# A block of cross-attention, latent attention and a quantised MLP on one core, rewritten so that six pairs of batches are in work at once

## The chip, the core and the metric

One core of one Trainium2 chip. The time is device time in microseconds (us) of one execution. Engines: PE (TensorE), DVE (VectorE), ACT (ScalarE), POOL (GpSimd), SP (SyncE, which here only issues DMAs).

## What is computed

There are 32 batches of 64 queries, each with a context of 1601 rows, width 256. Three sublayers follow one another, each on the layer norm of its input, and each is added to it:

```python
q, k_new, v_new = x @ wq.T, x @ wk.T, x @ wv.T          # cross attention
k, v = concat(ctx, k_new), concat(ctx, v_new)           # 1601 + 64 keys, no mask
x1 = x + softmax(q @ k.T / 16) @ v @ wo.T
c = x @ W_dkv.T                                         # latent attention, latent width 64
q, k, v = x @ W_q.T, c @ W_uk.T, c @ W_uv.T             # 16 heads of 16, causal over 64 keys
x2 = x1 + softmax(q @ k.T / 4) @ v @ W_o.T + b
gate, up = silu(qlinear(x, w_gate)), qlinear(x, w_up)   # width 1024
x3 = x2 + qlinear(gate * up, w_down)
# qlinear: activations rounded to 8 bits by their row's largest value, weights to -1, 0, 1
```

## The kernel before

Two batches, a *pair*, fill the 128 partitions: batch b of a pair has the half `half(b)` of 64. There are 16 pairs. All matmuls but those of the MLP are in f32, and the compiler makes two PE instructions of each. Where one batch has queries or keys of its own, the matmul has 64 output columns in the array (in the rows, `128*64`: 128 array rows by 64 array columns), and the matmuls of the two batches stand in turn, each on its half of the columns. Projections of both batches together are `128*128`.

What one pair needs, with the lines of the PE code:

- **Cross attention.** Turn of the normed input `xn1` (L290), queries and keys (L297), new values (L308); scores in four parts `cross_scores(i, n)` (L340, L349 for the new keys) into the four PSUM banks `S`, 3 parts of 512 keys and one of 65 + 64; the maximum on DVE in two parts (L661 over 1024, L665 over 641), exp on ACT in two parts (L976, L981); the 13 chunks of `prob` are turned (L363), copied to `prob_t` and multiplied with the context's rows (`cross_values`, L378); then output (turn L290, L308) and `x1`.
- **Latent attention.** `xn2` turned, latents (L401), queries (L297), keys (L412, 64 array rows), values (L417); keys are spread over the heads by a product with a 0/1 pattern (`spread_keys`: DVE L717 and POOL L1165, two instructions each). Scores of the 16 heads as two halves of 8 heads, each one bank: an identity matmul that lays down the causal mask (L422), then `q2_t` times the spread keys (L425). Maximum, shift (DVE) and exp (ACT) in halves, 8 turns (L435), and the values:

```python
for h in range(HP):                      # HP = 8 groups of two heads
    for b in range(2):
        mm = pe.matmul(O[half(b), h * HPW:(h + 1) * HPW], prob2_t[:, h, half(b)],
                       v_heads[:, b, h, :, :], start=True, stop=True)      # L445, 34 wide
```

- **MLP.** `xq` turned (L463), gate and up in halves of 512 (L471), tanh (ACT), products (DVE), largest value, rounding (ACT and DVE), `hq` turned (L486), down (L507), and `y_sb`.

**Order.** Each engine runs a list written by hand, `step(i, ...)`, with semaphores between the engines. In step i the cross attention of pair i, the latent attention and the MLP's first part of pair i-1, and the MLP's end of pair i-2 are interleaved; so three pairs are in work. Two steps at the end have no cross attention and code of their own (`step_last_latent`, `step_last_mlp`), in which the last rounding and the last copies are split in halves over ACT and DVE.

**Buffers.** The context of a pair (`ctx_t_sb`, 3.3 MB, and `rows_sb`, 3.1 MB) has one buffer each: SP issues the next pair's `ctx_t` when the last scores are done (wait on `scores_mm`), the next `rows` when `o1_mm` is. PSUM has fixed owners: S (4 banks), two T, O, M. The MLP's weights are loaded and made ternary in the first steps: sums on ACT (L1052), rounding on POOL (L1179), clipping on DVE (L835, L837), each a part of steps 0 and 1.

## Time and profile before

| | |
|---|---|
| median of 3 runs | 543.79 us (543.24 to 543.92) |
| profiled execution | 542.69 us, its span 540.9 us (1.8 us lie around the span) |
| busy | PE 499.6 us (92%), DVE 346.9 (64%), ACT 221.4 (41%), POOL 85.9 (16%) |
| granted clock, mean | 0.971 |
| one step in the middle | 30.77 us on PE |
| HBM read | 116.33 MB, 219 GB/s over the span |

A busy PE is not a PE at its peak, since its instructions overlap; what one stretch of work costs is read as the distance from its first instruction's start to the next stretch's. Some matmul records are missing from a trace.

### The profile page before, as it was taken

The page shows a single profiled execution, that of the slowest core. Times are in us where ns is not written, and L with a number is a line of the kernel's source. Part 1 is how long each engine was busy: PE and PEld are TensorE (multiplying, and loading weights), DVE is VectorE, ACT ScalarE, POOL GpSimd, SP SyncE. Part 2 cuts the span into 40 slices and gives each one's busy share as a digit, 9 for nine tenths or more (in the row PEclk, how much of TensorE's full clock was granted, in tenths as well). Part 3 has the DMA queues.
Part 4 walks back from the last instruction along what each step waited for, and adds up shares of the span by engine and source line. Part 5 has one row for each costly group of instructions (what it writes and reads, how often), then busy time and mean ns, then how long its engine had stood idle before and what let it go on. Part 6 is the DMA issues. An engine that isn't in the chain of part 4 may idle for free.

```text
span 540.9 us, 10041 instructions
## 1 busy us (share of the span) xinstructions
PE 499.6 (92%) x3733; PEld 305.3 (56%) x3764; DVE 346.9 (64%) x816; ACT 221.4 (41%) x505; POOL 85.9 (16%) x123
## 2 busy tenths in 40 slices
PE   5889799999999999999999999999999999999754
PEld 3465356656465666656465665656465665656332
DVE  1236767585766767586766767586666758575464
ACT  1237134453433445353443445353444445344131
POOL 1023221101112120112112120111212110110200
PEclk9999799999999999999999999999999999999686
DMA  8999966848486775838477684848577583830000
GB/s 283 359 378 385 312 221 208 290 119 312 129 288 234 243 284 165 310 122 293 164 253 273 230 279 146 305 125 289 205 243 284 188 308 121 299 128 11 0 11 10
DMA packets 62608, 119.09 MB, mean 220 GB/s; under 512 B 13792, under 2 KB 24544, under 8 KB 62176
## 3 DMA queue, kind: packets, MB, share of 16 engines
q1 hardware_dynamic: 62560, 118.45, 63.2%
q8 instruction: 30, 0.49, 0.4%
q14 instruction: 18, 0.15, 0.1%
HBM read 116.33 MB, written 2.10 MB: 219 GB/s over the span
## 4 chain that ended last, share of the span: by engine, by line
PE 53%; issue 25%; SPq 7%; DVE 7%; POOL 4%; DMA 3%; ACT 0%; POOLq 0%; DVEq 0%
PE S L340 15%; PE T L425 5%; PE O L378 5%; PE T L297 3%; POOL rstd L1144 3%; SPq L213 3%; PE M L308 3%; PE O L445 3%; PE T L363 3%; PE T L435 3%; PE M L507 3%; DMA last_sb<-in_ctx_last 3%; DVE xn L650 2%; PE S L471 2%; PE T L401 2%
## 5 line engine op out<-in xcount | busy, mean ns | idle before, releaser
L340 PE MATMUL S<-ctx_t_sb,qk_t 128*64 128x512 f32 (+1 forms) x512 | 97.5, 513 | 0.7 <-ACT qk_t L952 0.7
L378 PE MATMUL O<-rows_sb,prob_t 128*64 128x256 f32 x768 | 93.5, 385 | 0.1
L378 PEld LDWEIGHTS O<-rows_sb,prob_t 128*64 128x64 f32 x768 | 51.1, 136 | 28.0 <-issue 5.5
L340 PEld LDWEIGHTS S<-ctx_t_sb,qk_t 128*64 128x64 f32 x512 | 31.8, 138 | 54.3 <-issue 52.3
L1144 POOL TENSOR_TENSOR rstd<-var_eps,minus_half 128x1 f32<-128x1 f32 x48 | 26.4, 550 | 164.6 <-DVE var_eps L645 164.6
L1165 POOL TENSOR_TENSOR k_heads<-k_t,consts_sb 128x512 f32<-128x512 f32 x32 | 32.7, 1043 | 62.7 <-ACT k_t L1020 62.7
L1152 POOL TENSOR_SCALAR last_part<-last_sb,prob,rsum 128x256 f32<-128x256 f32 x16 | 8.9, 557 | 196.4 <-DVE rsum L683 171.0
L425 PE MATMUL T<-k_heads,q_t 128*64 128x512 f32 x128 | 35.4, 632 | 3.8 <-issue 3.8
L717 DVE TENSOR_TENSOR k_heads<-O,consts_sb 128x512 f32<-128x512 f32 x32 | 20.6, 686 | 21.5 <-PE O L412 21.5
L363 PE MATMUL T<-consts_sb,prob 128*128 128x128 f32 x208 | 32.4, 282 | 2.1 <-ACT prob L976 2.1
L1034 ACT ACTIVATE hidden<-hidden,qh 128x1024 f32<-128x1024 f32 x15 | 17.2, 1149 | 40.6 <-DVE qh L802 40.6
L725 DVE TENSOR_REDUCE smax<-T 128x8 f32<-128x512 f32 x32 | 22.0, 687 | 17.2 <-PE T L425 17.1
L650 DVE TENSOR_SCALAR xn<-x,mean_var,rstd 128x256 f32<-128x256 f32 x31 | 19.0, 614 | 20.6 <-POOL rstd L1144 20.6
L784 DVE SCALAR_TENSOR_TENSOR hidden<-gate_tanh,S 128x512 f32<-128x512 f32 x32 | 21.9, 683 | 13.9 <-ACT gate_tanh L1009 11.3
L363 PEld LDWEIGHTS T<-consts_sb,prob 128*128 128x128 f32 x208 | 23.9, 141 | 11.2 <-issue 6.5
L1000 ACT COPY prob_t<-T 128x512 f32<-128x512 f32 x16 | 9.4, 586 | 45.6 <-PE T L363 45.6
L988 ACT COPY mixed_sb<-O 64x256 f32<-64x256 f32 x32 | 11.8, 368 | 39.1 <-PE O L308 38.9
L1009 ACT ACTIVATE gate_tanh<-S,cg 128x512 f32<-128x512 f32 x32 | 22.0, 687 | 13.9 <-PE S L471 13.9
L661 DVE TENSOR_REDUCE max_part<-S 128x1 f32<-128x1024 f32 x16 | 19.4, 1214 | 10.8 <-PE S L340 10.8
L1044 ACT COPY hq_t<-O 128x1024 bf16<-128x1024 bf16 x14 | 14.2, 1012 | 29.6 <-PE O L486 29.6
L290 PE MATMUL T<-consts_sb,xn 128*128 128x128 f32 x64 | 13.9, 301 | 12.1 <-DVE xn L650 12.1
L790 DVE TENSOR_TENSOR hidden<-hidden,S 128x512 f32<-128x512 f32 x32 | 21.9, 686 | 1.0
(149 smaller groups left out, 917.6 us busy)
## 6 DMA issues: line engine op xcount, KB each, us to landing
ctx_t_sb<-in_ctx_t SPq DMA_DIRECT2D x96, 512.0 KB, 6.7
rows_sb<-in_ctx_rows SPq DMA_DIRECT2D x96, 512.0 KB, 6.4
ctx_t_sb<-in_ctx_t SPq DMA_DIRECT2D x32, 65.0 KB, 6.2
x_ln<-in_x SPq DMA_DIRECT2D x16, 128.0 KB, 6.5
mixed_sb<-in_ctx_tail SPq DMA_DIRECT2D x32, 64.0 KB, 7.7
last_sb<-in_ctx_last SPq DMA_DIRECT2D x32, 64.0 KB, 7.0
x_res<-in_x SPq DMA_DIRECT2D x16, 128.0 KB, 7.1
out<-y_sb SPq DMA_DIRECT2D x16, 128.0 KB, 6.4
```

The lines of the kernel that those rows point to most:

```text
L340: mm = pe.matmul(S[half(b), at:at + hi - lo], q_t[:, d, half(b)], ctx_t_sb[b][:, d, lo:hi], start=(d == 0), stop=(d == DC - 1))
L363: mm = pe.transpose(T[g % 2][:, (c % 4) * P:(c % 4 + 1) * P], prob[:, c * P:(c + 1) * P], ident)
L378: mm = pe.matmul(O[half(b), 0:D], prob_t[:, c, half(b)], rows, start=(c == 0), stop=(c == FULL), skip_group_check=True)
L425: mm = pe.matmul(T[e][half(b), :], q2_t[:, e, half(b)], k_heads[:, e, b, :, :], start=False, stop=True, skip_group_check=True)
L650: dve.tensor_scalar(dst[:], src[:], mean_var[n][:, 0:1], rstd[n][:], ALU.subtract, ALU.mult).then_inc(s[name], 1)
L717: ins = dve.tensor_tensor(k_heads[:, 0, b], src[:, b, :].unsqueeze(1).to_broadcast([P, NH, HALF]), head_rows.unsqueeze(2).to_broadcast([P, ...
L725: dve.tensor_reduce(smax[:, NH * e:NH * e + NH], T[e][:].rearrange("p (h k) -> p h k", k=HALF), AX.X, ALU.max).then_inc(s["smax_made"], 1)
L784: dve.scalar_tensor_tensor(out=hidden[:, n, :], in0=gate_tanh[:, n, :], scalar=1.0, in1=S[:, 2 * n * BANK:(2 * n + 1) * BANK], op0=ALU.add ...
L790: dve.tensor_tensor(hidden[:, n, :], hidden[:, n, :], S[:, (2 * n + 1) * BANK:(2 * n + 2) * BANK], ALU.mult).then_inc(s["hidden_made"], 1)
L1009: act.activation(gate_tanh[:, n, :], S[:, 2 * n * BANK:(2 * n + 1) * BANK], ACT.Tanh, scale=cg[:]).then_inc(s["tanh_made"], 1)
L1144: pool.tensor_tensor(rstd[n][:], var_eps[n][:], minus_half[:], ALU.pow)\
L1165: ins = pool.tensor_tensor(k_heads[:, 1, b], k2_t[:, HALF * b:HALF * b + HALF].unsqueeze(1).to_broadcast([P, NH, HALF]), head_rows.unsquee ...
```

## The change

The kernel is written anew; the mathematics and each pair's work are the same. Its parts:

1. **Six pairs in work.** Each engine has a step in which every stage of work stands once, each with a pair number of its own, and the same list runs from fill to end (`for t in range(-5, pairs + 1)` on PE). A stage whose pair does not exist is skipped. There is no code for the last pairs.
2. **Context double-buffered.** `ctx_t_sb`, `mixed_sb` and the rows' first 8 of 12 chunks have two buffers, the last 4 chunks (`rows_end_sb`) one. SP's list is written out with the few waits that are left.
3. **Latent attention in quarters.** Latents are made twice, one copy on each half of the partitions (`w_dkv` has 128 columns). Keys, values, scores and the product with the values then use 64 array rows by 64 array columns, four matmuls on the four quarters of the array, with two PSUM banks.
4. **Shared banks.** All eight banks are one tensor `PS`, and each is used by several stages in turn: banks 0 to 3 by the cross scores, and between them by gate, `xn2`, `xq`, down (0, 1), new values, turned probabilities (2), `o1`, x1, latent keys (3).
5. **Values end with the first chunks.** The product with the context's rows runs in the order values3 (the mixed chunk), values1 | all scores of the next pair | values2, values0, as one accumulation in bank 5.
6. **Changes of form.** One maximum and one exp over all 1665 columns; `spread` in one instruction per engine; one copy for the latent values instead of four; two DVE copies of turned probabilities and the latents' copy now on ACT; three small scale products (`ch`, `ch127`, `sd`) on POOL; the clipping of the weights in one piece in `quantise_gate_up`, and `w_down` loaded only after it.

```diff
-        ctx_t_sb = [sb(f"ctx_t_sb{b}", [P, DC, KV]) for b in range(2)]
+        ctx_t_sb = [[sb(f"ctx_t_sb{h}{b}", [P, DC, KV]) for b in range(2)] for h in range(2)]
...
             def latent_values(j):
-                for h in range(HP):
-                    if h % 4 == 0:
-                        after(pe, f"prob2_t_made{h // 4}", j + 1)
-                    for b in range(2):
-                        mm = pe.matmul(O[half(b), h * HPW:(h + 1) * HPW], prob2_t[:, h, half(b)],
-                                       v_heads[:, b, h, :, :], start=True, stop=True)
+                for h in range(HP):
+                    for b in range(2):
+                        for t in range(2):
+                            mm = pe.matmul(pv_banks(t)[half(b), h * HPW:(h + 1) * HPW], prob2_t[half(t), h, half(b)],
+                                           v_heads[p % 2][half(t), b, h, :], start=True, stop=True, skip_group_check=True)
...
             def latent_scores(i, e):
-                pe.matmul(T[e][:], ident16[:], hidden16[:], start=True, stop=False, skip_group_check=True)
-                for b in range(2):
-                    mm = pe.matmul(T[e][half(b), :], q2_t[:, e, half(b)], k_heads[:, e, b, :, :], ...)
+                for b in range(2):
+                    for r in range(2):
+                        pe.matmul(banks[r][half(b), :], ident16[half(r), half(r)], hidden16[half(r), :, :], ...)
+                for e in range(DC):
+                    for b in range(2):
+                        for r in range(2):
+                            mm = pe.matmul(banks[r][half(b), e * GH * HALF:(e + 1) * GH * HALF],
+                                           q2_t[half(r), e, half(b)], k_heads[half(r), e, b, :, :], ...)
...
-                dve.tensor_reduce(max_part[:, 0:1], S[:, 0:SPLIT], AX.X, ALU.max).then_inc(s["max_lo_made"], 1)
-                dve.tensor_reduce(max_part[:, 1:2], S[:, SPLIT:KEYS], AX.X, ALU.max)\
+                dve.tensor_reduce(max1[:], PS[:, 0:KEYS], AX.X, ALU.max).then_inc(s["max_made"], 1)
...
+            def step(t):                              # PE
+                up_0(t)
+                turn_prob2_1(t + 1)
+                turn_prob2_0(t + 1)
+                up_1(t)
+                turn_xn2(t + 2)
+                turn_prob2(t + 3)
+                turn_prob3(t + 3)
+                latent_values(t + 1)
+                latents(t + 2)
+                latent_queries(t + 2)
+                turn_o2(t + 1)
+                down(t - 1)
+                new_values(t + 4)
+                if t == -2:
+                    sum_gate_up(0)
+                latent_out(t + 1)
+                if t == -1:
+                    sum_down(0)
+                latent_keys_values(t + 2)
+                values3(t + 3)
+                values1(t + 3)
+                scores0(t + 4)
+                scores3(t + 4)
+                scores1(t + 4)
+                scores2(t + 4)
+                values2(t + 3)
+                values0(t + 3)
+                latent_scores(t + 2)
+                turn_xq(t + 1)                        # waits exp_done(t + 4)
+                turn_xn1(t + 5)
+                turn_o1(t + 3)
+                turn_prob0(t + 4)
+                gate_1(t + 1)
+                gate_0(t + 1)
+                cross_out(t + 3)
+                keys(t + 5)
+                turn_hq(t)
+                queries(t + 5)
+                turn_prob1(t + 4)
+            for t in range(-5, pairs + 1):
+                step(t)
```

What PE issues around the product with the context's rows, in the middle of the program. Before, rows of PE from the turn of `prob` to the first gate (x8 are 8 matmuls, two instructions each):

```order
L363 MATMUL T<-consts_sb,prob 128x128 x8
L290 MATMUL M<-consts_sb,o 128x128 x2
L378 MATMUL O<-rows_sb,prob_t 64x256 x8
L308 MATMUL M<-w_o_sb,o_t 128x256 x2
L363 MATMUL T<-consts_sb,prob 128x128 x4
L378 MATMUL O<-rows_sb,prob_t 64x256 x8
L363 MATMUL T<-consts_sb,prob 128x128
L378 MATMUL O<-rows_sb,prob_t 64x256 x8
L463 MATMUL M<-ident,xq 128x128 x2
L378 MATMUL O<-mixed_sb,prob_t 64x256 x2
L471 MATMUL S<-w_gate_q,xq_t 128x512 x2
```

Now, on PE from the latent keys and values (L552, L556) to the latent scores (L569, L574); L402 is the product with the context, L382 the scores:

```order
L552 MATMUL PS<-ckv_t,w_uk_sb 64x128 x4
L556 MATMUL PS<-w_uv_sb,ckv_t 64x128 x4
L402 MATMUL PS<-mixed_sb,prob_t 64x256 x2
L402 MATMUL PS<-rows_sb,prob_t 64x256 x8
L382 MATMUL PS<-ctx_t_sb,qk_t 64x512 x4
L382 MATMUL PS<-ctx_t_sb,qk_t 64x65 x4
L387 MATMUL PS<-qk_t 64x64 x4
L382 MATMUL PS<-ctx_t_sb,qk_t 64x512 x8
L402 MATMUL PS<-rows_end_sb,prob_t 64x256 x8
L402 MATMUL PS<-rows_sb,prob_t 64x256 x8
L569 MATMUL PS<-hidden,ident 64x512 x4
L574 MATMUL PS<-k_heads,q_t 64x256 x8
```

All matmuls with 64 array columns of the context now stand in one row; before, turns and projections of 128 columns stood between them.

Around the latent scores and the product with the latent values. Before, on PE, from the first scores of a step:

```order
L340 MATMUL S<-ctx_t_sb,qk_t 64x512 x8
L422 MATMUL T<-hidden,ident 128x512
L425 MATMUL T<-k_heads,q_t 64x512 x2
L422 MATMUL T<-hidden,ident 128x512
L425 MATMUL T<-k_heads,q_t 64x512 x2
L340 MATMUL S<-ctx_t_sb,qk_t 64x65 x4
L349 MATMUL S<-qk_t 64x64 x4
L486 MATMUL O<-ident,hq 128x128 x8
L340 MATMUL S<-ctx_t_sb,qk_t 64x512 x4
```

Now, on PE, from the turns of the latent probabilities (L408) to down (L654):

```order
L408 MATMUL PS<-consts_sb,prob 128x128 x8
L413 MATMUL PS<-w_up_q,xq_t 128x512 x2
L362 MATMUL PS<-consts_sb,xn 128x128 x2
L393 MATMUL PS<-consts_sb,prob 128x128 x5
L598 MATMUL PS<-v_heads,prob_t 64x17 x32
L536 MATMUL PS<-xn_t,w_dkv_sb 128x128 x2
L368 MATMUL PS<-xn_t,w_q_sb 128x128 x4
L362 MATMUL PS<-consts_sb,o 128x128 x2
L654 MATMUL PS<-w_down_q,hq_t 128x256 x8
```

The latent scores have left the middle of the cross scores; the product with the latent values has 32 matmuls of 17 columns where it had 16 of 34.

## Rows read from the trace of the kernel before

**Rows 1.** Stretches of the span: PE, PEld, DVE, ACT, POOL busy, clock, DMA share, GB/s.

```profile
0.00:54.00 54.00, 43.24 (x294) 25.92 (x296) 18.97 (x42) 21.30 (x44) 9.87 (x17) 1.00 1.00 352
54.00:76.00 22.00, 17.72 (x104) 11.72 (x105) 14.98 (x36) 5.71 (x16) 4.84 (x6) 0.84 0.97 327
76.00:475.95 399.95, 391.07 (x3030) 241.34 (x3055) 274.37 (x651) 173.53 (x403) 64.21 (x91) 1.00 0.66 230
500.70:540.90 40.20, 23.70 (x119) 13.17 (x120) 20.88 (x50) 10.06 (x20) 3.83 (x5) 0.69 0.02 7
```

**Rows 2.** PE in order of time, one step: start, duration, line, tiles, instructions.

```profile
260.59 3.65 PE L340 MATMUL S<-ctx_t_sb,qk_t 128*64 128x512 f32 x16
...
265.82 1.08 PE L425 MATMUL T<-k_heads,q_t 128*64 128x512 f32 x4
266.73 0.40 PE L340 MATMUL S<-ctx_t_sb,qk_t 128*64 128x65 f32 x8
...
270.65 0.60 PE L435 MATMUL T<-consts_sb,prob 128*128 128x128 f32 x4
271.08 0.60 PE L507 MATMUL M<-w_down_q,hq_t 128*128 128x256 bf16 x4
271.61 1.13 PE L445 MATMUL O<-v_heads,prob_t 128*64 128x34 f32 x32
272.67 1.09 PE L363 MATMUL T<-consts_sb,prob 128*128 128x128 f32 x8
...
273.93 1.95 PE L378 MATMUL O<-rows_sb,prob_t 128*64 128x256 f32 x16
275.81 1.13 PE L308 MATMUL M<-w_o_sb,o_t 128*128 128x256 f32 x4
276.77 0.60 PE L363 MATMUL T<-consts_sb,prob 128*128 128x128 f32 x4
277.30 1.95 PE L378 MATMUL O<-rows_sb,prob_t 128*64 128x256 f32 x16
...
283.87 1.03 PE L308 MATMUL O<-wo_sb,o_t 128*128 128x256 f32 x4
284.73 1.05 PE L297 MATMUL M<-xn_t,wq_sb 128*128 128x128 f32 x8
...
290.28 0.48 PE L412 MATMUL O<-ckv_t,w_uk_sb 64*128 64x128 f32 x2
...
291.35 3.65 PE L340 MATMUL S<-ctx_t_sb,qk_t 128*64 128x512 f32 x16
```

**Rows 3.** The same view, a window inside the first L378 block of 16.

```profile
274.20 1.47 PE L378 MATMUL O<-rows_sb,prob_t 128*64 128x256 f32 x12
```

**Rows 4.** Groups by line and form: busy us, mean ns, idle before.

```profile
L661 DVE TENSOR_REDUCE max_part<-S 128x1 f32<-128x1024 f32 x16 | 19.4, 1214 | 10.8 <-PE S L340 10.8
L665 DVE TENSOR_REDUCE max_part<-S 128x1 f32<-128x641 f32 x16 | 13.0, 816 | 1.0 <-PE S L340 1.0
L976 ACT ACTIVATE prob<-S,minus_max 128x1024 f32<-128x1024 f32 x16 | 17.8, 1114 | 0.0
L981 ACT ACTIVATE prob<-S,minus_max 128x641 f32<-128x641 f32 x16 | 12.6, 788 | 0.0
L1052 ACT ACTIVATE w_gate_q<-w_raw 128x2048 bf16<-128x2048 f32 x1 | 1.9, 1912 | 0.7 <-DMA w_raw<-in_w_up 0.7
L1179 POOL TENSOR_SCALAR w_raw<-w_raw,wrecip 128x2048 f32<-128x2048 f32 x3 | 5.9, 1973 | 14.0 <-DVE wrecip L824 14.0
```

**Rows 5.** PE in order of time, in the first steps; in brackets the idle time before.

```profile
18.31 1.13 PE L308 MATMUL O<-wv_sb,xn_t 128*128 128x256 f32 x4
...
62.76 0.39 PE L463 MATMUL M<-ident,xq 128*128 128x128 bf16 x2 [3.67 <-DVE xq L765]
```

**Rows 6.** All engines in order of time: the last pair's `x1`, and the last instruction.

```profile
500.29 0.42 DVE L698 TENSOR_TENSOR x<-O,x_res 128x256 f32<-128x256 f32 x1
...
538.29 0.48 DVE L814 SCALAR_TENSOR_TENSOR y_sb<-M,sd,x1b 128x256 f32<-128x256 f32 x1 [1.79 <-PE M L507]
```

More of the change, by code:

```diff
@@ L178, in after @@
-        def after(eng, name, value):
-            if not (isinstance(value, int) and value <= 0):
-                eng.wait_ge(s[name], value)
-        def x2_of(j):
-            return x1b if isinstance(j, int) and j == pairs - 1 else x2
-        def alone(eng):
-            eng.wait_ge(s["zeros_made"], 3)
-        def run(eng, step):
-            step(0, True, False, False, True)
-            step(1, True, True, False, True)
-            for i in range(2, pairs - 1):
-                step(i, True, True, True, True)
-            step(pairs - 1, True, True, True, False)
-            step(pairs, False, True, True, False)
-            step(pairs + 1, False, False, True, False)
+        PS = ctx.enter_context(nc.psum_tensor("PS", [P, 8 * BANK], F32))
@@ new lines, in _ @@
+            for p in range(3, pairs):
+                load_ctx0(p)
+                load_ctx1(p)
+                load_ctx3(p)
+                load_ctx2(p)
+                load_x_ln(p + 1)
+                load_last(p - 1)
+                load_x_res(p - 1)
+                store(p - 5)
+                load_rows0(p)
+                load_rows1(p)
+                load_rows2(p)
+                load_mixed(p)
+            load_last(pairs - 1)
+            load_x_res(pairs - 1)
+            store(pairs - 5)
@@ L282, in _ @@
+            store(pairs - 4)
+            store(pairs - 3)
+            store(pairs - 2)
+            store(pairs - 1)
+            for n in range(2):
+                sp.wait_ge(s[f"y_out{n}"], 16 * pairs // 2)
         @block.tensor
@@ L499, in down @@
-            def down(k, part, bank=M, last=False):
-                if last:
-                    after(pe, f"hq_half_t_made{part}", 1)
-                elif part == 0:
-                    after(pe, "hq_t_made", k + 1)
-                for c in range(part * IC // 2, (part + 1) * IC // 2):
-                    mm = pe.matmul(bank[:, 0:D], hq_t[:, c, :], w_down_q[:, c, :],
-                                   start=(c == 0), stop=(c == IC - 1), skip_group_check=True)
-                if part == 1:
-                    mm.then_inc(s["down_mm"], 1)
@@ L628, in _, with down @@
-            pe.wait_ge(s["consts_in"], 16)
-            cross_front_turn(0)
-            pe.wait_ge(s["cross_in"], 16 * 2)
-            cross_queries(0)
-            cross_keys(0)
-            pe.wait_ge(s["consts_made"], 2)
-            run(pe, step)
+            @each_pair
+            def down(p):
+                pe.wait_ge(s["ckv_made"], due(p + 3))
+                pe.wait_ge(s["hq_t_made"], due(p))
+                pe.wait_ge(s["gated1"], due(p + 1))
+                for c in range(IC):
+                    mm = pe.matmul(bank(1)[:, 0:D], hq_t[:, c, :], w_down_q[:, c, :], start=(c == 0), stop=(c == IC - 1))
+                mm.then_inc(s["down_mm"], 1)
@@ new lines, in sum_gate_up, with sum_down @@
+            @each_pair
+            def sum_gate_up(p):
+                if p == 0:
+                    pe.wait_ge(s["wabs01_made"], 1)
+                pe.wait_ge(s["zeros_made"], 2)
+                pe.matmul(bank(3)[:, 0:2], ones[:], wabs[:, 0:2], start=True, stop=True).then_inc(s["wsum01_mm"], 1)
+            @each_pair
+            def sum_down(p):
+                pe.wait_ge(s["q2_made"], due(p + 1))
+                pe.matmul(bank(7)[:, 2:3], ones[:], wabs[:, 2:3], start=True, stop=True).then_inc(s["wsum2_mm"], 1)
@@ L947, in _ @@
+            for t in range(-3, pairs + 3):
+                step(t)
         @block.scalar
         def _(act):
-            def copy_q_k(i):
-                after(act, "qk_mm", i + 1)
-                after(act, "scores_mm", i)
-                act.copy(qk_t[:], M[:]).then_inc(s["qk_made"], 1)
-            def copy_turned(i, mm, src, dst, done, used=None):
-                after(act, mm, i + 1)
-                if used is not None:
-                    after(act, used, i)
-                act.copy(dst[:], src).then_inc(s[done], 1)
@@ new lines, in _, with step @@
+            pool.wait_ge(s["zeros_made"], 2)
+            def step(t):
+                down_scale(t - 30)
+                if t == 30:
+                    round_down(0)
+                root3(t - 29)
+                weigh_last(t - 27)
+                spread_keys_hi(t - 28)
+                add_bias(t - 28)
+                root1(t - 25)
+                root2(t - 27)
+                hidden_factor(t - 29)
+                if t == 27:
+                    round_gate_up(0)
+            for t in range(25, pairs + 30):
+                step(t)
```

1623 lines of the change are left out of this document (822 added, 801 removed).

## Prediction, made before the changed kernel ran

> **What bounds the kernel now.** I read the stretches of the span first. From 76 to 476 us PE is busy 391.07 of 399.95 us at full clock, while DVE is busy 274 and the DMA engines 66% [rows 1]. These are 13 steps, so a step is 30.77 us, and PE is its bound: the same stretch of scores starts at 260.59 and at 291.35 [rows 2]. DVE works 21.1 us in a step, and HBM could give more than it does (352 GB/s in the first 54 us against 230) [rows 1]. So three things count: what a step costs PE, how long until steps are full, and what follows the last full one. Before, that was 76.0 us ahead of step 2, 13 steps of 30.77, 24.7 us for step 15 up to its `x1`, and a tail of 40.2 us [rows 1, 6]. In the tail PE is busy 23.7 us at a clock of 0.69: a chain of one pair, not work.
>
> **What a step costs PE.** The distances between starts say more than durations. Four instructions of L308 take 0.86 us among other 128-column work (283.87 to 284.73), and 0.96 behind a block of 64 columns (275.81 to 276.77). Four turns take 0.43 (270.65 to 271.08), and 0.53 ahead of such a block (276.77 to 277.30). The block itself, 16 instructions of L378, takes 1.88 us (273.93 to 275.81) [rows 2], while inside it 12 instructions last 1.47 with a last one of about 0.38, so a pair of instructions on the two column halves takes 1.09 / 5 = 0.218, and 8 pairs 1.74 [rows 3]. Going into the 64-column form and out again thus costs 0.10 + 0.10 + 0.14 = 0.34 us, 0.17 a change of form. In the order before I count 21 changes of form in a step (ten blocks of 64 columns, and keys and values with 64 array rows); in the new one 6: into and out of latent values, into latent keys and values, to values3, to the latent scores, and out. That is 15 x 0.17 = 2.5 us less.
>
> *Latent scores.* Two pairs of 512 columns take 0.91 us with one change of form (265.82 to 266.73) [rows 2], so 0.43 a pair; four of them and two mask matmuls of about 0.21 (an estimate: half of a pair, being bf16) are 2.1 us. Now 16 instructions of 256 columns go to four quarters of the array. That two column halves run at once is shown (0.218 for two); that two row halves do too, no row shows. If they do, four fours of 0.22 and one of masks are 1.1 us: 1.0 less. If not, nothing is gained. The nearest row is that of the column halves, so I take 1.0.
>
> *Latent keys and values.* 1.07 us (290.28 to 291.35) [rows 2], some 0.86 without changes of form; now four fours of 128 columns, 0.12 each: 0.35 less, or nothing if rows don't overlap. I take 0.35.
>
> *Latent values.* 32 instructions take 1.06 us (271.61 to 272.67) [rows 2], some 0.94 without changes, 0.059 a pair, though each is only 34 wide; the 65-wide ones of L340, 4 pairs in 0.40 us with the last one's 0.22 [rows 2], need no more. So here the width does not count, and halving it to 17 gains nothing, while the instructions double to 64. Between 0 more (a four costs what a pair did) and 0.95 more (every two cost 0.059) I take 0.45, the middle, as no row is nearer to one. The Trainium skill, "TensorEngine Tiling (Array Packing)", Instruction Overhead, speaks against this edit: each matmul has some 60 cycles of overhead, and one shouldn't take the tiling factor from a dimension that is already small. By that, as an estimate from its figure at 2.4 GHz, 64 instructions are 1.6 us, 0.2 us a step over what I take.
>
> *Waits.* PE stands idle 8.9 us in the 13 steps [rows 1]; part is missing records, so I count 0.3 a step as wait that goes. As to new ones, the tightest is the maximum and exp over all columns, in which banks 0 to 3 are closed to PE. By slope of the two widths [rows 4] the maximum is 1.88 us and the exp 1.66; with the negation, the sum's read-out and four hand-overs some 4.3 to 4.5. Behind it PE has values2, values0 (1.74 each) and the latent scores (1.1 + 0.2): 4.8 us, before `turn_xq` waits for `exp_done`. I followed the other waits round one step with the durations of the same operations: `turn_xn1`, `gate_1`, `cross_out` and values3 (which waits for `x2_made`) come out within 0.3 us of ready. The copies that move to ACT leave it at some 15 us a step, DVE has 19, POOL 5: none is a bound. I add 0.3 for such waits. Transfers: 7.2 MB a pair in 27 us is 267 GB/s, under 352; the next context is asked for some 19 us before it is used and takes 12. Double-buffering costs nothing, and gains nothing in full steps, since no scores wait for it now.
>
> Step: 30.77 - 2.5 - 1.0 - 0.35 + 0.45 - 0.3 + 0.3 = 27.4 us.
>
> **Until steps are full.** The first scores end at 18.3 (there new values start) [rows 5]; now new values are ahead of them, still at half clock: 19.2. Maximum and exp: PE goes on at 23.6. Steps -4 and -3 hold one and two pairs' cross attention, but the second's scores wait for their context: 12.5 MB have to come, 35.5 us at 352 GB/s [rows 1], and the rate is lower at first: 37. They end at 39.2; values2, values0 3.5, exp_done at 43.6, then 4.0 of PE work: step -3 ends at 47.6. Step -2: 3.2 us of work, then PE waits in `sum_gate_up` for the sum of weights: 17.9 MB by 51, then two sums with read-out (1.91 + 0.19 each) [rows 4] until 55, scaling until 56. Then keys and values, values, scores(2) 8.9, and 3.5 + 1.3 + 4.0 to the step's end: 73.7; such idle times (4 us at 19 and at 51) lower the clock, as 3.67 us at 59 did [rows 1, 5], +3: 76.7. Rounding on POOL (two of 1.97) [rows 4] and clipping on DVE follow, so `w_down` and everything behind it on SP is asked for at 64: scores(3) get their context by 86, needed at 90. Step -1 is nearly full: 24.8. Step 0 starts at 101.5.
>
> **The rest.** Eleven full steps of 27.4: 402.9. In step 11 the last scores end 16.8 us in, at 419.7. From there to the last `x1` is one more step with no scores but the same waits, 27.9: 447.6. The tail was 40.2 [rows 6]. Its chain is the same, but the uniform order has the work of pair 14 in front of it, and nothing is split in halves: rounding, `hq_t` copy and gate add about 2.3, the other pair's work 1. With 43.5 the span is 491.1. Around it lie 1.8 us, as in the profiled execution of 542.69, which itself is 1.1 below the median of 543.79: **493 us**, 0.907 of before.
>
> As a sum: 16 x 27.1 of work is 434; 59 are idle or cold, where before it was about 53. The gain is the step (16 x 3.4 = 54 us), not the deeper interleaving, which just doesn't lose it.
>
> **Rivals.**
> - *The hand-overs don't fit* (0.2). Each of the tight ones is computed to 0.1 to 0.3 us, and an in-order PE adds each miss. One more us a step: 493 + 12 = 505. For it: in steps before, waits were covered by wide margins. Against: DVE and ACT have a third of their time free.
> - *The array's row halves don't overlap* (0.1). Latent scores +1.0, keys and values +0.35, values +0.5 a step, 1.85 x 15 = 28: 521. For it speaks only that no row shows it. With latent values alone so, +0.5 x 15: 500, inside the likeliest's range. (By the overhead that the Trainium skill's page on tiling gives, above, the time would be 496.)
> - *Fill or end are longer* (0.07): the wait on `wquant01_made` holds SP's whole list. If it came 8 us later (clipping queued behind the maximum of pair 2 on DVE), scores(3) wait for context: +8 to +20, so 501 to 513.
> - *Slower than before* (0.04). Banks 0 to 3 as a ring: gate, `xq`, `o1`, turned probabilities, down and latent keys all have to be out before the next scores, and nothing of them may start before exp. If DVE reached the maximum late, all would shift. Between `latent_out` and the scores' end DVE has 5.6 us of work in 7.8 us of time. The time passes 544 if a step is over 31.8, so if DVE is 6.6 us late: that is against all rows I have.
> - *No change* (0.01): the same at 4.4 us a step lost.
>
> The likeliest has 0.58, 484 to 501. Bounds of the unknown costs: latent values 0 to +0.95, half a us of waits, 3 us of cold clock. Range with the first rival and part of the third: **482 to 512**. A measurement of this kernel tells 0.2%, 1.1 us. Faster 0.95, same 0.01, slower 0.04.
>
> **What would show it.** Right: in the middle the scores of one pair and the next start 27.4 us apart; four instructions of the latent scores start within some 0.03 us and fours are 0.22 apart; L598 takes 1.4 us and PE waits before `turn_xq` under 0.3; the first full step starts near 101; the last `x1` lies 43 us before the end. Wrong: DVE or ACT as releaser of several PE waits in each step, fours 0.43 apart, idle DMA with PE waiting for `ctx_t` after 70 us, or a clock under 1 in full steps.

## The result, and the profile after

| | kernel before | changed kernel |
|---|---|---|
| median | 543.51 us (540.51 to 543.92) | **488.12 us** (487.25 to 488.95) |
| ratio | | 0.8991, 95% interval 0.8955 to 0.9027 |
| profiled execution | 542.69 us, span 540.9 | 488.22 us, span 486.1 |

Forecast were 493 us and a range of 482 to 512. In the stretches of the span the columns are the same as in [rows 1]; the stretches are pairs 0 and 1 alone, step -2, step -1, the eleven full steps, and what lies behind the last `x1`:

```profile
0.00:54.00 54.00, 38.85 (x242) 24.67 (x243) 9.74 (x24) 14.39 (x29) 3.16 (x12) 0.94 0.96 335
54.00:79.90 25.90, 20.28 (x166) 12.24 (x165) 13.84 (x24) 10.32 (x18) 9.75 (x7) 0.87 0.74 264
79.90:105.96 26.06, 24.97 (x270) 17.74 (x270) 12.88 (x34) 12.47 (x27) 4.00 (x8) 1.00 1.01 345
105.96:399.82 293.86, 293.16 (x3146) 216.48 (x3155) 202.94 (x454) 142.40 (x287) 60.17 (x103) 1.00 0.79 269
441.39:486.10 44.71, 26.05 (x290) 17.53 (x289) 29.35 (x67) 17.36 (x28) 7.10 (x14) 0.79 0.04 13
```

In the full steps PE is busy 293.16 of 293.86 us, against 391.07 of 399.95 in [rows 1]; the view of waits shows none on PE between 110 and 400 us. DVE falls from 274 us in 13 steps (21.1 a step) to 203 in 11 (18.4). The fourth row shows what a step now is, the work of PE and nothing else; the second and the last show where the rest lies.

This is one step on PE in order of time, as in [rows 2]; what counts is the distance between starts:

```profile
281.86 1.92 PE L402 MATMUL PS<-rows_end_sb,prob_t 128*64 128x256 f32 x16
283.58 1.93 PE L402 MATMUL PS<-rows_sb,prob_t 128*64 128x256 f32 x16
285.44 0.41 PE L569 MATMUL PS<-hidden,ident 64*64 64x512 bf16 x4
285.68 1.03 PE L574 MATMUL PS<-k_heads,q_t 64*64 64x256 f32 x16
286.64 0.29 PE L618 MATMUL PS<-ident,xq 128*128 128x128 bf16 x2
...
294.69 1.12 PE L598 MATMUL PS<-v_heads,prob_t 64*64 64x17 f32 x64
295.74 0.71 PE L536 MATMUL PS<-xn_t,w_dkv_sb 128*128 128x128 f32 x4
296.29 1.06 PE L368 MATMUL PS<-xn_t,w_q_sb 128*128 128x128 f32 x8
297.18 0.38 PE L362 MATMUL PS<-consts_sb,o 128*128 128x128 f32 x2
...
298.27 1.03 PE L374 MATMUL PS<-wv_sb,xn_t 128*128 128x256 f32 x4
299.14 1.03 PE L374 MATMUL PS<-w_o_sb,o_t 128*128 128x256 f32 x4
300.10 0.45 PE L552 MATMUL PS<-ckv_t,w_uk_sb 64*64 64x128 f32 x8
300.37 0.40 PE L556 MATMUL PS<-w_uv_sb,ckv_t 64*64 64x128 f32 x8
300.78 0.65 PE L402 MATMUL PS<-mixed_sb,prob_t 128*64 128x256 f32 x4
301.23 1.92 PE L402 MATMUL PS<-rows_sb,prob_t 128*64 128x256 f32 x16
302.96 2.15 PE L382 MATMUL PS<-ctx_t_sb,qk_t 128*64 128x512 f32 x16
...
305.14 3.63 PE L382 MATMUL PS<-ctx_t_sb,qk_t 128*64 128x512 f32 x16
308.58 0.63 PE L402 MATMUL PS<-rows_end_sb,prob_t 128*64 128x256 f32 x4
```

From the last rows' values to those of the next pair it is 308.58 - 281.86 = **26.72 us**; in [rows 2] a step was 30.77. Masks and latent scores (L569, L574) take 1.20 us together, against 0.91 for two of the four score pairs alone before; latent keys and values (L552, L556) 0.68 against 1.07; the 64 instructions of the latent values 1.05 against 1.06 for 32. Inside these stretches the instructions start in groups of four: four of L574 within 0.02 us and the next four 0.215 later, four of L598 within 0.025 and the next 0.059 later.

The maximum and the exp, which in [rows 4] were two each, as the other engines show them in the same step (L382 ends its scores at 281.86):

```profile
282.09 1.89 DVE L745 TENSOR_REDUCE max<-PS 128x1 f32<-128x1665 f32 x1 [2.68 <-PE PS L382]
...
284.20 1.65 ACT L1019 ACTIVATE prob<-PS,minus_max 128x1665 f32<-128x1665 f32 x1 [8.20 <-DVE minus_max L750]
285.75 0.19 ACT L1019 ACTIVATION_READ_ACCUMULATOR prob<-PS,minus_max 128x1 f32 x1
```

The exp is out at 285.94 and `turn_xq` starts at 286.64: 0.70 us to spare, and nobody waits.

The first steps, which answer to [rows 5], and SP's own issues in that stretch:

```profile
53.62 1.03 PE L374 MATMUL PS<-wv_sb,xn_t 128*128 128x256 f32 x4
59.55 0.59 PE L662 MATMUL PS<-wabs,ones 128*128 128x2 f32 x2 [4.90 <-ACT w_up_q L993]
...
62.75 2.59 PE L402 MATMUL PS<-rows_sb,prob_t 128*64 128x256 f32 x16
```

```profile
43.77 0.80 SPq L201 DMA_DIRECT2D rows_end_sb<-in_ctx_rows  x2
...
45.80 0.59 SPq L232 DMA_DIRECT2D w_raw<-in_w_gate  x1
```

SP stood from 34.7, when it had issued the rows ahead, to 43.8 at the request for the last rows of pair 1 (it waits for the third values of pair 0), the gate and up weights were asked for behind it, ACT's first sum began at 55.6, and PE stood 4.90 us. (L402 is followed by the scores at 65.17.) Afterwards 16 instructions of L402 take 2.42 us (62.75 to 65.17) in place of 1.73: the granted clock is 0.50 from 59.5 to 62.75 us and 0.71 in this stretch, so PE runs in part at the lower of its two clocks, 1.2 GHz.

The end, as in [rows 6]:

```profile
441.39 0.42 DVE L770 TENSOR_TENSOR x<-PS,x_res 128x256 f32<-128x256 f32 x1 [0.16 <-PE PS L374]
...
483.49 0.48 DVE L912 SCALAR_TENSOR_TENSOR y_sb<-PS,sd,x 128x256 f32<-128x256 f32 x1 [4.14 <-PE PS L654]
```

### The profile page after: what moved, and what is told of

It reads as the page before. It is cut to its first block, busy times and chain, and to the rows that moved or that the text cites. A ratio compares the mean times of both kernels' runs of the same rounds, so it can differ in the third digit from the quotient of the medians.

```text
span 486.1 us, 11152 instructions
## 1 busy us (share of the span) xinstructions
PE 444.3 (91%) x4580; PEld 318.6 (66%) x4596; DVE 298.2 (61%) x668; ACT 216.8 (45%) x426; POOL 92.3 (19%) x154
## 4 chain that ended last, share of the span: by engine, by line
PE 77%; SPq 8%; DMA 6%; DVE 4%; issue 2%; ACT 1%; POOL 1%; DVEq 0%
PE PS L402 17%; PE PS L382 15%; PE PS L374 7%; PE PS L368 7%; PE PS L413 6%; SPq L195 4%; DMA ctx_t_sb<-in_ctx_t 4%; PE PS L393 4%; PE PS L598 3%; PE PS L654 3%; PE PS L408 3%; PE PS L574 2%; PE PS L362 2%; DMA w_raw<-in_w_up 2%; PE PS L536 2%
## 5 line engine op out<-in xcount | busy, mean ns | idle before, releaser
L382 PE MATMUL PS<-ctx_t_sb,qk_t 128*64 128x512 f32 (+1 forms) x512 | 95.1, 508 | 4.1 <-DMA ctx_t_sb<-in_ctx_t 4.1
L1019 ACT ACTIVATE prob<-PS,minus_max 128x1665 f32<-128x1665 f32 x16 | 26.4, 1651 | 139.1 <-DVE minus_max L750 139.1
L745 DVE TENSOR_REDUCE max<-PS 128x1 f32<-128x1665 f32 x16 | 30.3, 1892 | 70.0 <-PE PS L382 70.0
L382 PEld LDWEIGHTS PS<-ctx_t_sb,qk_t 128*64 128x64 f32 x512 | 37.2, 138 | 50.9 <-issue 44.8
L402 PE MATMUL PS<-rows_sb,prob_t 128*64 128x256 f32 x512 | 62.2, 382 | 0.0
L402 PEld LDWEIGHTS PS<-rows_sb,prob_t 128*64 128x64 f32 x512 | 43.4, 139 | 12.9 <-issue 0.9
L393 PE MATMUL PS<-consts_sb,prob 128*128 128x128 f32 x208 | 30.7, 273 | 0.8 <-ACT prob_t L1030 0.8
L402 PE MATMUL PS<-rows_end_sb,prob_t 128*64 128x256 f32 x256 | 30.7, 379 | 0.0
L402 PEld LDWEIGHTS PS<-rows_end_sb,prob_t 128*64 128x64 f32 x256 | 21.5, 137 | 12.5 <-issue 7.8
L393 PEld LDWEIGHTS PS<-consts_sb,prob 128*128 128x128 f32 x208 | 24.2, 141 | 1.3 <-ACT prob_t L1030 1.3
L362 PE MATMUL PS<-consts_sb,xn 128*128 128x128 f32 x64 | 12.9, 285 | 10.5 <-DVE xn L723 10.5
L1116 ACT ACTIVATE hidden<-hidden,qh 128x1024 f32<-128x1024 f32 x16 | 18.4, 1148 | 8.9 <-DVE qh L898 8.9
```

What stands on the lines that cost most here:

```text
L362: mm = pe.transpose(dst[:, c * P:(c + 1) * P], src[:, c * P:(c + 1) * P], ident)
L382: mm = pe.matmul(PS[half(b), at:at + hi - lo], q_t[:, d, half(b)], ctx_t_sb[p % 2][b][:, d, lo:hi], start=(d == 0), stop=(d == DC - 1))
L393: mm = pe.transpose(dst[:, (c % 4) * P:(c % 4 + 1) * P], prob[:, c * P:(c + 1) * P], ident)
L402: mm = pe.matmul(dst[half(b), 0:D], prob_t[:, c, half(b)], rows, start=start and c == chunks[0], stop=stop and c == chunks[-1], skip_group ...
L745: dve.tensor_reduce(max1[:], PS[:, 0:KEYS], AX.X, ALU.max).then_inc(s["max_made"], 1)
L1019: act.activation(prob[:], PS[:, 0:KEYS], ACT.Exp, bias=minus_max[:], scale=1.0 / D ** 0.5, accum_out=sum1[:]).then_inc(s["exp_done"], 1)
```

## The experiments

All times stand beside 488.1 us and a step of 26.72 us; a step is read as the distance of two exps of ACT in the middle of the trace.

### Four and eight more changes of form

```diff
-                latent_queries(t + 2)
                 turn_o2(t + 1)
                 down(t - 1)
-                new_values(t + 4)
...
                 values3(t + 3)
+                latent_queries(t + 2)
                 values1(t + 3)
+                new_values(t + 4)
                 scores0(t + 4)
```

(from step 0 on.) 

> From step 0 on, the latent queries stand between the values of the last and of the second four chunks, and the new values of the next pair between those and its scores: two stretches of full matmuls are put between quartered ones, four more changes of form in a step, with not one matmul more or less. Theory (a change of form costs TensorE 0.15 to 0.17 us): 26 changes for the latent queries of 13 steps and 22 for the new values of 11, 48 in all, +7 to +8 us: a step of 27.3 to 27.4 us where the changed kernel has 26.72, and 495 to 496.5 us where it has 488.1. Rival (a change of form costs nothing, and the shorter step comes from shorter matmuls alone): 26.7 us and 488.

The second run cuts the queries, the first values and the new values in two and lays the pieces alternately. 

> The same with the latent queries and the new values in two pieces each, every piece between quartered matmuls: eight more changes of form in a step than the changed kernel has, twice what the run with four has, and again not one matmul more or less. Theory: cost in proportion, a step of 27.9 to 28.1 us and 502 to 504.5 us (96 changes at 0.15 to 0.17 us). Rival (what costs is a lost overlap with what stands behind one particular stretch, not the change itself): the same as with four, 495 to 496.5. Rival (free): 488.

Measured: 507.34 us, ratio 0.9367 (0.9341 to 0.9393), a step of 27.94; and 533.67 us, 0.9858 (0.9831 to 0.9884), a step of 29.99. Both far more than I expected. PE in order of time, with four:

```profile
282.55 0.65 PE L402 MATMUL PS<-mixed_sb,prob_t 128*64 128x256 f32 x4
283.13 1.16 PE L368 MATMUL PS<-xn_t,w_q_sb 128*128 128x128 f32 x8
284.22 1.95 PE L402 MATMUL PS<-rows_sb,prob_t 128*64 128x256 f32 x16
286.10 1.13 PE L374 MATMUL PS<-wv_sb,xn_t 128*128 128x256 f32 x4
287.16 2.17 PE L382 MATMUL PS<-ctx_t_sb,qk_t 128*64 128x512 f32 x16
...
289.39 1.03 PE L382 MATMUL PS<-ctx_t_sb,qk_t 128*64 128x512 f32 x4
...
306.68 0.71 PE L536 MATMUL PS<-xn_t,w_dkv_sb 128*128 128x128 f32 x4
307.59 0.44 PE L362 MATMUL PS<-consts_sb,o 128*128 128x128 f32 x2 [0.20 <-DVE o L828]
```

And the same view with eight:

```profile
301.10 0.70 PE L513 MATMUL PS<-wv_sb,xn_t 128*128 128x256 f32 x2
303.08 0.45 PE L382 MATMUL PS<-ctx_t_sb,qk_t 128*64 128x65 f32 x8 [1.28 <-issue]
```

The matmuls from values3 to the scores of 64 columns take, with four, 289.39 - 282.55 = 6.84 us. In the changed kernel the same take 0.45 + 1.73 + 2.18 + 0.89 + 0.87 = 6.12. So four changes of form cost 0.72 us, **0.18 each**, as expected. With eight, the same stretch runs from 294.71 to 303.56, 8.85 us; without the 1.28 of idle time that is 1.45 more than 6.12, again 0.18 each. From one stretch of 128 x 128 to another nothing is paid: in the changed kernel four instructions of L374 take 0.86 us (288.51) and 0.87 (298.27) among such work, and 0.96 (299.14) ahead of 64 x 64. The rival that a change is free has fallen, and so has the one that only one place costs.

What I had not priced are the waits. The queries had stood between the latent values and the turn of `o2`; without them L536 takes 0.91 us to the next start in place of 0.55, until DVE's `o2` is there, and L362 another 0.06; 0.13 come behind L556 (0.54 to the next start, in place of 0.41), for which no run shows the cause. Forms and these 0.55 us make up the 1.22 to within 0.05. With eight, the second half of the new values is late for ACT's copy: it starts at 301.83, the copy of the latent values stands behind it on ACT and ends at 302.98, and `scores3` waits for that one. So these runs show the price of a change of form by the distances, not by their totals.

### The latent scores without row halves

```diff
-k_heads = sb("k_heads", [P, DC, 2, GH, HALF])
+k_heads = sb("k_heads", [P, DC, 2, NH, HALF])
...
-    q2_t[half(r), e, half(b)], k_heads[half(r), e, b, :, :],
+    q2_t[:, e, half(b)], k_heads[:, e, b, GH * r:GH * r + GH, :],
```

> One buffer for a pair's turned context in place of two: the first quarter of a pair is asked for when the scores of the pair before have ended. Theory (from pair 2 on the second buffer is not used: the transfer is asked for behind the wait of the last rows, which the order on TensorE puts behind the scores of the pair before anyway): step 26.7 us as before; only pair 1's context, which lands before the scores of pair 0 end, comes later, +0 to +5 us in the fill: 488 to 493 us. Rival (the second buffer carries part of the gain): TensorE waits for the context in every step, 27.5 us or more, over 498 us.

> The latent scores over all 128 rows again, halved in output partitions alone: the spread keys have eight heads in place of four (twice the elements for VectorE and GpSimd each), and the mask and the keys run two at a time, not four. Since the space is needed it has one buffer for the turned context, and is to be held against the run that has that alone. Theory (the two row halves run beside each other, so quarters halve the 1.2 us that masks and scores take now): +1.1 to +1.3 us on TensorE in each step, a step of 27.8 to 28.1 us, +15 to +18 us against the run with one buffer. Rival (row halves run one behind the other, and the step is shorter by the fewer changes of form alone): +0 to +0.2 us a step.

Measured: with one context buffer alone 488.07 us, 0.9013 (0.8980 to 0.9045), a step of 26.72: no difference. With full rows as well 505.76, 0.9326 (0.9304 to 0.9347), a step of 27.69. PE in order of time in the latter:

```profile
292.15 1.92 PE L404 MATMUL PS<-rows_sb,prob_t 128*64 128x256 f32 x16
293.88 0.63 PE L571 MATMUL PS<-hidden,ident 128*64 128x512 bf16 x4
294.31 1.95 PE L576 MATMUL PS<-k_heads,q_t 128*64 128x256 f32 x16
296.19 0.29 PE L620 MATMUL PS<-ident,xq 128*128 128x128 bf16 x2
```

Masks and scores take 2.31 us in place of 1.20, 1.11 more; the values ahead of them take 1.73 (292.15 to 293.88) in place of 1.86, since one change of form is gone. Together that is the 0.97 by which the step grew. Row halves do run beside each other, here for fp32 on four quarters; with the saved change of form counted the quarters are worth some 1.15 us. That the second context buffer does nothing in full steps is shown too: the two steps are the same to 0.01 us.

### Width of the latent values

```diff
-    mm = pe.matmul(pv_banks(t)[half(b), h * HPW:(h + 1) * HPW], ..., v_heads[p % 2][half(t), b, h, :], ...)
+    mm = pe.matmul(pv_banks(t)[half(b), h * HPW:(h + n) * HPW], ..., v_heads[p % 2][half(t), b, h:h + n, :], ...)
```

> The latent values' 64 matmuls write 34 columns in place of 17 (the second 17 are overwritten by the next head's; the last head's stay at 17), their number unchanged. Theory (what one of these costs is its weights, 64 columns of fp32, and its start, not its columns: in the changed kernel 64 of them took 1.05 us, as long as 32 did before): again 1.05 us, a step of 26.7 us and 488 us in all. Rival (columns count): 17 more columns at 4 passes per fp32 column, 0.03 us for each group of four, +0.45 us a step, 494 us.

Measured: 487.73 us, 0.9015 (0.8982 to 0.9049), a step of 26.71. One line of PE's order of time in that run settles it; to the next start (296.20) it is 1.05 us:

```profile
295.15 1.12 PE L599 MATMUL PS<-v_heads,prob_t 64*64 64x34 f32 x64
```

That is what I expected, and the rival that columns count has fallen: at these widths neither 17 nor 34 columns is what is paid. A group of four takes some 0.059 us as a pair did before, and going from 32 to 64 instructions cost nothing either.

### How much is to spare behind the maximum

```diff
-                latent_scores(t + 2)
                 turn_xq(t + 1)
                 turn_xn1(t + 5)
+                latent_scores(t + 2)
```

> The latent scores stand behind the turning of xq, not before it, so that 1.2 us less of TensorE's work covers the way from the last score over VectorE's maximum and ScalarE's exp back to TensorE. Theory (that way has 0.5 to 0.7 us to spare in the changed kernel, and everything that TensorE could do meanwhile stands before it): TensorE waits 0.5 to 0.7 us in every step, the step 27.2 to 27.4 us, the whole 495 to 499 us; VectorE's maximum of the latent scores comes 0.6 us later and nothing waits for that. Rival (the way has a microsecond or more to spare): 26.7 us a step and 488.

The second run lengthens the other side. 

> The maximum and the exp of the cross scores in two parts each, columns 0 to 1023 and 1024 to 1664, with an addition of the two sums: one more instruction on VectorE and one on ScalarE in the way from the last score to the turning of the probabilities. Theory (there are 0.5 to 0.7 us to spare in that way, and the two more fixed costs are about 0.3 to 0.6 us): TensorE waits 0 to 0.2 us a step, 488 to 491 us. Rival (the way is exactly covered, nothing to spare): +0.4 to +0.6 us a step, 494 to 497 us.

Measured: 504.28 us, 0.9304 (0.9273 to 0.9336), a step of 27.76; and 488.43 us, 0.9000 (0.8975 to 0.9026), a step of 26.71. The engines in order of time in one step of the run with less cover:

```profile
293.56 1.93 PE L402 MATMUL PS<-rows_sb,prob_t 128*64 128x256 f32 x16
295.73 0.19 ACT L1019 ACTIVATION_READ_ACCUMULATOR prob<-PS,minus_max 128x1 f32 x1
...
295.98 0.29 PE L618 MATMUL PS<-ident,xq 128*128 128x128 bf16 x2 [0.49 <-ACT prob L1019]
296.39 0.44 PE L362 MATMUL PS<-consts_sb,xn 128*128 128x128 f32 x2
```

The total of the first missed my 495 to 499; only the wait for exp is what I expected: from L402 to L618 it is 2.42 us in place of 1.86, 0.56 more, which is 1.20 of lost cover less some 0.65 to spare. But `turn_xn1` came up against a second release that the same cover had hidden: DVE's `xn1` takes from 295.93 to 296.33, and L362 starts 0.41 behind L618 in place of 0.12. That is 0.85 of the 1.04 by which the step grew; the 0.19 left are about the price of one change of form, and this order has one more, since the quarters now stand between two stretches of 128 x 128. With split maximum and exp the sum's read-out ends at 287.45 and `turn_xq` starts at 287.78: of 0.70 us to spare 0.37 are used up, and the step does not change. So the first run gives the size of the slack, and the second shows that it is more than 0.37.

### The fill

```diff
             load_rows1(1)
+            load_gate_up(0)
             load_rows2(1)
             load_mixed(1)
-            load_gate_up(0)
```

> The gate and up weights are asked for ahead of the last rows of pair 1, whose request waits on SyncE for the third values of pair 0; nothing else changes. Theory (the fill is 4 us longer than I had forecast because these weights, asked for behind that wait, land at 55.6 us, ScalarE sums them up to 59.5 us, and TensorE stands 4.9 us): they land at 46 to 50 us, ScalarE sums right behind its copies, TensorE's wait falls to under 1 us, the whole 483 to 485 us. Rival (the fill is bound by the transfers, and what comes earlier here makes the rows, or the context of pair 2, late by as much): 487 to 489 us, with the wait moved to the third values or to the scores of pair 2.

Measured: 487.34 us, 0.8987 (0.8967 to 0.9008): not to be told from the changed kernel. That is the rival's range, but not its mechanism, for the wait has not moved. The weights were asked for 10 us earlier, and yet PE's order of time shows

```profile
58.63 0.59 PE L662 MATMUL PS<-wabs,ones 128*128 128x2 f32 x2 [3.38 <-ACT w_up_q L993]
```

since ACT's sums begin behind its copies at 54.69 and take 3.8 us. Part of the 1.5 us won was lost in a longer stretch at the lower clock (L402 from 61.83 to 65.01, 3.18 us at a clock of 0.54, in place of 2.42 at 0.71). My theory had named the landing as the cause, and it was only the first of two: next came ACT.

```diff
+                dve.tensor_reduce(wabs[:, 1:2], w_raw[:, 1, :], AX.X, ALU.add,
+                                  apply_absolute_value=True).then_inc(s["wabs01_made"], 1)
...
                 copy_prob_t0(t + 3)
+                if t == -2:
+                    sum_abs_gate(0)
...
-                if t == -2:
-                    sum_abs_gate_up(0)
```

> As the run that asks for the gate and up weights earlier, and their sums are taken apart: ScalarE sums the gate weights right behind the first copy of pair 1's probabilities (48.7 us), where it stands idle, and VectorE sums the up weights behind the norm of pair 0 (about 51.8 us, some 2.1 us long). Theory (in the last run 3.4 of the 4.9 us stayed since ScalarE's two sums, 3.8 us, began only at 54.7 behind its copies, and after the wait TensorE ran 3.5 us at half its clock): both sums are done by about 54 us, TensorE hardly waits for them and keeps its clock, and the kernel takes 482 to 484 us where the changed kernel takes 488.1. Rival (what follows is bound elsewhere, by the rounding on GpSimd and VectorE or by the context of pair 2): the wait turns up again before step -1 ends, 486 to 487.5 us.

Measured: **481.04 us**, 0.8880 (0.8852 to 0.8909), 1 us under what I expected; the rival has fallen. The first row is DVE's sum, the others PE in order of time in the same run: PE goes straight on, and keeps its clock (L402 takes 1.73 us to the next start, 57.84):

```profile
50.69 2.28 DVE L920 TENSOR_REDUCE wabs<-w_raw 128x1 f32<-128x2048 f32 x1
```

```profile
54.11 0.28 PE L664 MATMUL PS<-wabs,ones 128*128 128x2 f32 x2
...
56.11 1.90 PE L402 MATMUL PS<-rows_sb,prob_t 128*64 128x256 f32 x16
```

The exp of pair 3 starts at 91.87 us in place of 98.58, 6.7 earlier: 4.9 of the wait, the rest from the clock and from waits for context. The last `x1` comes 6.7 earlier too (434.69 in place of 441.39); what this profile has beyond that, 1.5 us, lies in the tail, whose code is the same, at a clock of 0.85 in place of 0.79.

> The same, and three things more in the transfers of the fill, paid for in space by one buffer for the turned context in place of two: the down weights have a place of their own and are asked for without a wait, the last rows have two buffers, and gate and up are asked for ahead of pair 1's rows. Theory: the waits for the context of pair 3 in step -1 (0.2 and 0.7 us, behind the request of the down weights at 70.6) go as well, 481 to 483.5 us; the full steps stay at 26.7 us. Rival (more is asked for at once, and the rows of pair 1 or the context of pair 2 land late for it): 484 to 488 us, with the wait on TensorE at the values of pair 1.

Measured: 483.44 us, 0.8921 (0.8894 to 0.8947), 2.4 us more than the run before by the medians, though the intervals overlap; the number is at the upper edge of what I expected and 0.6 under the rival's. What the rival said happens, but in another place: the rows of pair 1 came in time, the context of pair 2 did not, as PE's order of time in this run shows:

```profile
58.25 1.94 PE L382 MATMUL PS<-ctx_t_sb,qk_t 128*64 128x512 f32 x8 [1.08 <-DMA ctx_t_sb<-in_ctx_t]
61.57 0.45 PE L382 MATMUL PS<-ctx_t_sb,qk_t 128*64 128x65 f32 x8 [1.38 <-DMA ctx_t_sb<-in_ctx_t]
```

In the run with the sums alone the first of these is missing and the second is 0.70. The first 54 us move 353 GB/s here (347 with the sums alone, 335 in the changed kernel), and the down weights (1 MB) now stand ahead of this context; what is asked for ahead of its need pushes back what is needed. The single buffer has a small part in it: SP stood from 39.97 to 40.84 us until pair 1's scores were done. The edits were not taken apart. Nor are 2.4 us their price: the exp of pair 3 (92.88 against 91.87) and the last `x1` (435.68 against 434.69) come 1.0 us later, while the tail, whose code is the same, takes 44.8 us at a clock of 0.75 where it took 42.8 at 0.85.

### The tail, and the best version

> The same, and three things in the tail, for the last pair alone: both up products stand right behind the gate's, ahead of the pair before's turned hidden values; rounding, clipping, turning and copying go in two halves over ScalarE and VectorE; VectorE spreads both halves of the latent keys, in place of GpSimd one. Theory: -1.0 to -1.3 us for the up products, -1.2 to -1.6 for the halves, -0.6 to -0.9 for the keys, 478 to 480.5 us. Rival (VectorE is the bound of the tail, and what it takes over comes back on it): 480.5 to 482.5 us.

Measured: 480.86 us, 0.8871 (0.8845 to 0.8898): 2.6 us less than the run it was put on (the two intervals just touch), where I had expected 2.8 to 3.8. The number lies in the rival's range, and in one of the three places so does the mechanism. Counted from the start of the last `x1`, the masks of the latent scores start 0.83 us earlier (10.30 in place of 11.13), but VectorE, which now spreads both halves, is later with `xq`, and `turn_xq` starts only 0.25 earlier (12.59 in place of 12.84), not 0.6 to 0.9. Of the 2.7 us that the profiles differ by, 2.2 lie behind the last gate. The granted clock in the tail was 0.80 in place of 0.75, and no run separates its share from that of the edits.

> The sums taken apart and the gate and up weights asked for earlier, as in the run of 481.0 us, with two buffers for the turned context and the rest of the transfers as in the changed kernel, and the three edits of the tail that took 2.6 us from the run they were put on (483.4 to 480.9). Theory (fill and tail have nothing to do with one another, and the three edits in the transfers cost 2.4 us): 481.0 - 2.6 = 478.4 us, 477.5 to 479.5. Rival (the tail's 2.6 us came in part from the clock that TensorE was granted there): 480 to 481 us.

Its edits are those two of the fill (weights asked for earlier, sums on two engines) and the three of the tail:

```diff
                 keys(t + 5)
+                if t == pairs - 2:
+                    up_0(t + 1)
+                    up_1(t + 1)
                 turn_hq(t)
...
+                if p == pairs - 1:
+                    spread(dve, k_heads[:, 1], k2_t[:, 1, :]).then_inc(s["k_heads_hi"], 1)
```

Measured: **479.12 us** (477.30 to 481.51), 0.8847 (0.8816 to 0.8878). That beats both kernels, the changed one by 9.0 us. From the 481.04 of the sums alone it can't be told apart, since the intervals overlap. Fill and tail added up as expected (477.5 to 479.5), but that rests on a price of 2.4 us for the transfers, of which the profiles show 1.0. The rival, that part of the tail's 2.6 us came from the clock, is not excluded. The six executions of this version take 477.3 to 481.5 us at mean clocks of 0.982 to 0.968, those with the sums alone 480.0 to 483.1 at 0.979 to 0.970; at like clocks the tail's edits are worth some 0.5 to 1.7 us.

## Why the prediction was right

The result, 0.899 of before, lies 5 us under the forecast. By the terms of its own sum, with the rows above (step 0 starts at 105.96, step 11 at 398.96, the last scores end at 415.44):

| term | forecast | measured | off |
|---|---|---|---|
| step 0 starts | 101.5 | 105.96 | +4.5 |
| eleven steps | 301.4 | 293.0 | -8.4 |
| step 11 up to the last scores | 16.8 | 16.5 | -0.3 |
| from there to the end of the last `x1` | 27.9 | 26.4 | -1.5 |
| tail | 43.5 | 44.3 | +0.8 |

Errors of both signs stood against each other; without the fill's error it would have been 484.

*Changes of form, -2.5 us a step: right.* 15 x 0.17 from three distances of [rows 2, 3] were to be 15 x 0.18, as two experiments show, and the third that moved the latent scores agrees.

*Latent scores in quarters, -1.0: right*, and the rival of row halves one behind the other has fallen: 0.97 us a step shown by the run that undoes it, 1.15 with the change of form counted that it saves. *Latent keys and values, -0.35:* 0.39 in the distances, with the change of form counted in. No run undid this edit alone.

*Latent values, +0.45: the term that was mis-sized.* It measured 0.0. A four costs what a pair did, the lower end of my two. I took the middle since no row was nearer to one end, and that was not so: the same argument that carried the latent scores (quarters of the array run side by side) applied here, and said 0. The Trainium skill's page "TensorEngine Tiling (Array Packing)", Instruction Overhead, which I had set against the edit, isn't borne out as I counted it, 60 cycles for every instruction one after the other: by that estimate it was 1.6 us, and the 64 instructions took 1.05, 0.016 us each.

*Waits, -0.3 + 0.3: the second was 0.* PE waits for nothing in full steps, and the rival of hand-overs that don't fit has fallen. It was nearer than the trace shows: 0.65 to 0.70 us are to spare behind the exp, and taking 1.2 us of cover cost 0.85 us of waiting a step. With this term and the latent values at 0 my sum gives 26.62; it was 26.72. That it comes so near is in part luck, because the measured terms (15 x 0.18, 0.97 to 1.15, 0.39) alone make 4.1 to 4.2 us and the step fell by 4.05: nothing shows the 0.3 us of waits that were to go, and no run took them apart.

*Double-buffered context:* that it gains nothing in full steps is shown. The reason is the list on SP, where the next context stands behind the wait of the last rows, which PE's order puts behind the scores.

*The fill, 101.5: the step that failed.* I had the weights land at 51 and the sums done at 55, from the bytes and the rate of [rows 1]. SP stood 9 us in the wait for `values_mm2` with the weights behind it, and from 42.4 to 45.8 us the DMA engines ran nearly dry (142, 7 and 160 GB/s in three slices of 1.1 us). I had weighed SP's wait on `wquant01_made`, but not this one, which the code shows as plainly. The two runs on the fill settle it: landing and ACT's place for the sums were both in the way, and with both gone the exp of pair 3 comes 6.7 us earlier. A second error was hidden behind that wait: PE reached the sum of weights at 54.6 us and not at 50.8, for the scores of pair 1 ended at 41.84 and not at 39.2. With the wait gone step 0 starts at 99.26, 2.2 us under my 101.5.

*The third rival* named the wait on `wquant01_made`. It did hold SP longer than I had reckoned: the down weights were asked for at 70.55 us and not at 64, and the DMA engines stood from 65 to 70. But PE waited only 0.9 us for context after 70 us, where I had priced 8 us of delay at 8 to 20. So one of my signs of being wrong showed, at a tenth of its price.

*The tail, 43.5:* measured 44.3, a chain of one pair with PE at a clock of 0.79. The same code took 42.8 us at 0.85 and 44.8 at 0.75 in the profiles of two other runs, so a hit to 0.8 us says little.

*The sum itself:* 491.1 + 1.8 is 493, but by its own words 1.1 more was due for the median over the profiled execution, 494. That changes nothing above.

## What to carry to other kernels

Read what an instruction costs in an in-order TensorE program from the distances between starts, at the edges between forms too: here each edge was 0.18 us, more than the difference between 17 and 34 columns. When work is moved for such a gain, list what its old place covered: in the run with eight more edges the cover that went cost more than the edges, and where it was 1.2 us shorter it cost 0.85 a step. In a fill go through every wait on the queue that issues transfers before counting bytes. And read what an edit of a few microseconds does from its own stretch: the tail took 42.8 to 44.8 us with the same code, as the clock was granted.

## What the hardware showed that I had not expected

- A four of small fp32 matmuls on the quarters of the array takes 0.059 us, with 17 columns as with 34, and is no dearer than the pair that it replaces.
- A wait of PE is paid twice in the fill: behind idle times of 4.9 and of 3.4 us the granted clock was 0.50, and the 16 instructions of L402 that follow soon took 2.42 us (clock 0.71) and 3.18 us (0.54) in place of 1.73.
- A norm on DVE took longer beside GpSimd's work. In the changed kernel's tail the norm of 128x256 took 1.12 us while GpSimd spread the keys; in full steps the same line takes 0.40 to 0.67. In the run with the tail's edits, where VectorE spreads all of the last keys, it took 0.82, now beside an addition of GpSimd (0.79). That is an observation; no run left the two apart, and the cause is not shown. The two rows, in order of time, from the changed kernel:

```profile
451.17 1.04 POOL L185 TENSOR_TENSOR k_heads<-k_t,consts_sb 128x512 f32<-128x512 f32 x1
451.23 1.12 DVE L723 TENSOR_SCALAR xn<-x,mean_var,rstd 128x256 f32<-128x256 f32 x1 [0.46 <-POOL rstd L1178]
```
